# Query squares on ScalarE, the output offset as a TensorE product, and mask maxima from plain rows in a cross-attention kernel

## What was changed

The query's bank is now read twice by ScalarE: once for `q_t`, once with Square for `squares`; GpSimd no longer squares, and the bank is freed after the second. GpSimd no longer adds `bias_tile` either. VectorE splits the offset once into two half-precision rows, scaled by 64, and each `project` starts with one product of a matrix of 1/64 with these rows, 512 columns wide, upon which the projection accumulates. The mask maximum is no longer taken per batch from the transposed mask, 16 times 512 columns, but from the mask's own rows, loaded in four parts of 128 x 1024 and reduced in the half steps of batches 4, 7, 10 and 13.

```diff
--- before.py
+++ after.py
@@ -520,6 +520,7 @@
 LIMIT = 33.0
 FILL = 54.0
 LIFT = 512.0
+MASK_CHECKS = (4, 7, 10, 13)
 GROUPS_X = ((0,), (1, 2), (3, 4, 5), (6, 7, 8, 9, 10), (11, 12, 13, 14, 15))
 X_LOAD = tuple(b if b < 4 else 2 + b // 2 for b in range(B))
 X_LOADS = X_LOAD[-1] + 1
@@ -632,14 +633,18 @@
         key_bias_of = st.sb("key_bias_of", [P, KC, 2], F32)
         value_bias = st.sb("value_bias", [P, KC], F32)
         bias_wide = st.sb("bias_wide", [P, KC, P], F32)
+        bias_halves = st.sb("bias_halves", [32, 2, D], F16)
+        bias_parts = st.sb("bias_parts", [32, D], F16)
+        mask_rows = st.sb("mask_rows", [P, B * S * KEYS // P // 4], F32)
         masks = [mask[:, 0], mask[:, 1], mask2[:, :]]
         loaded = {k: st.sem(f"loaded_{k}") for k in ("keys", "key_bias", "query", "wv", "bias", "wo")}
         x_loaded = [st.sem(f"x_loaded{n}") for n in range(X_LOADS)]
+        mask_rows_loaded = st.sem("mask_rows_loaded")
         mask_loaded = [st.sem(f"mask_loaded{n}") for n in range(3)]
         s = {k: st.sem(k) for k in (
-            "zeroed", "blocks", "bias_wide", "biased", "key_bias_of", "task", "out", "normed", "scores", "masked",
+            "zeroed", "blocks", "bias_wide", "bias_high", "bias_low", "bias_parts", "key_bias_of", "task", "out", "normed", "scores", "masked",
             "filled", "exp", "values", "sums", "ln", "recip", "heads", "residual", "steps", "var", "logged", "std", "terms",
-            "squared", "mask_peak", "out_dve", "stored", "spilled")}
+            "q_t", "mask_peak", "out_dve", "stored", "spilled")}
         ps = g.psum
         ps_s = ps[:, 0:4, :]
         ps_v, ps_u = ps[:, 4, :], ps[:, 5, :]
@@ -688,9 +693,14 @@
                 load_mask(2)
                 for b in range(4, B):
                     load_x(b)
+                mask_parts = io["mask0"].rearrange("(c p r) k -> c p (r k)", p=P, c=4)
+                sp.dma_start(mask_rows[:, :], mask_parts[0]).then_inc(mask_rows_loaded, 16)
                 for b in range(3, B):
                     sp.wait_ge(s["masked"], 4 * (b - 2))
-                    sp.wait_ge(s["mask_peak"], b - 2)
+                    if b - 2 in MASK_CHECKS[:3]:
+                        c = MASK_CHECKS.index(b - 2)
+                        sp.wait_ge(s["mask_peak"], c + 1)
+                        sp.dma_start(mask_rows[:, :], mask_parts[c + 1]).then_inc(mask_rows_loaded, 16)
                     load_mask(b)
                     if b in (6, 7):
                         c = b - 6
@@ -704,9 +714,10 @@
 
             @block.gpsimd
             def _(pool):
+                nc.gpsimd.memset(g.ones_rows[:, :], 1.0 / WS).then_inc(s["zeroed"], 1)
                 nc.gpsimd.memset(g.ones_blocks[:, :], 0.0).then_inc(s["zeroed"], 1)
                 nc.gpsimd.memset(vbd[:, :, :, :], 0.0).then_inc(s["zeroed"], 1)
-                pool.wait_ge(s["zeroed"], 2)
+                pool.wait_ge(s["zeroed"], 3)
                 for e in range(2):
                     nc.gpsimd.memset(g.ones_blocks[KEYS * e:KEYS * (e + 1), HD * e:HD * (e + 1)], 1.0).then_inc(s["blocks"], 1)
                     pool.wait_ge(s["blocks"], e + 1)
@@ -722,21 +733,8 @@
 
                 def residual(n, half):
                     wait_out(pool, "project", n, half)
-                    pool.wait_ge(s["biased"], n + 1)
                     rows = g.res[:, TPB * n + 2 * half:TPB * n + 2 * half + 2, :]
                     nc.gpsimd.tensor_tensor(rows, rows, y[:, half], ALU.add).then_inc(s["residual"], 1)
-
-                def square_queries(n, m):
-                    wait_out(pool, "query", n, m)
-                    if m == 0 and n % 2 == 0 and n >= 4:
-                        wait_task(pool, "query_norms", n // 2 - 2)
-                    nc.gpsimd.tensor_tensor(squares[:, n % 4, m], q_t[:, m], q_t[:, m], ALU.mult).then_inc(s["squared"], 1)
-
-                def add_bias(b):
-                    rows = g.res[:, TPB * b:TPB * (b + 1), :]
-                    pool.wait_ge(s["normed"], TPB * (b + 1))
-                    pool.wait_ge(s["out_dve"], outs_by(TASK[("bias",)], True) + 1)
-                    nc.gpsimd.tensor_tensor(rows, rows, bc(g.bias_tile[:, :], 1, TPB), ALU.add).then_inc(s["biased"], 1)
 
                 norm(0, range(TPB))
                 norm(1, range(TPB))
@@ -746,10 +744,6 @@
                             residual(n - 2, half)
                         if n + 2 < B:
                             norm(n + 2, (0, 1) if half == 0 else (2, 3))
-                        if n < B:
-                            square_queries(n, half)
-                    if n < B:
-                        add_bias(n)
 
             @block.tensor
             def _(pe):
@@ -794,11 +788,13 @@
                 def project(n, half):
                     b = bank()
                     pe.wait_ge(s["heads"], 2 * n + 2)
+                    pe.wait_ge(s["bias_parts"], 2)
+                    nc.tensor.matmul(ps[:, b, :], g.ones_rows[:, :], bc(bias_parts[:, :], 1, 2), start=True, stop=False)
                     for t in range(2):
                         out = ps[:, b, D * t:D * (t + 1)]
                         q = P * (2 * half + t)
                         for k in range(KC):
-                            last = nc.tensor.matmul(out, heads_t[:, n % 2, k, q:q + P], wo[:, k, :], start=(k == 0), stop=(k == KC - 1))
+                            last = nc.tensor.matmul(out, heads_t[:, n % 2, k, q:q + P], wo[:, k, :], start=False, stop=(t == 1 and k == KC - 1))
                     last.then_inc(s["task"], 1)
 
                 def bias():
@@ -818,7 +814,7 @@
 
                 def scores(h):
                     n, m = divmod(h, 2)
-                    wait_out(pe, "query", n, m)
+                    pe.wait_ge(s["q_t"], h + 1)
                     wait_out(pe, "keys", m, n // (B // 2))
                     if h:
                         pe.wait_ge(s["masked"], 2 * h)
@@ -885,7 +881,7 @@
                         wait_out(pe, "keys", 1, n // 3)
                         norms(k_squares)
                     if n >= 2 and n % 2 == 0:
-                        pe.wait_ge(s["squared"], 2 * n)
+                        wait_out(pe, "query", n - 1, 1)
                         norms(squares[:, (n - 2) % 4], squares[:, (n - 1) % 4])
 
             @block.scalar
@@ -922,9 +918,10 @@
 
                 def query(n, m):
                     b = bank()
-                    if n:
-                        act.wait_ge(s["squared"], 2 * (n - 1) + m + 1)
-                    nc.scalar.activation(q_t[:, m], ps[:, b, :], ACT.Identity, bias=g.query_bias[:, m:m + 1]).then_inc(s["out"], 1)
+                    nc.scalar.activation(q_t[:, m], ps[:, b, :], ACT.Identity, bias=g.query_bias[:, m:m + 1]).then_inc(s["q_t"], 1)
+                    if m == 0 and n % 2 == 0 and n >= 4:
+                        wait_task(act, "query_norms", n // 2 - 2)
+                    nc.scalar.activation(squares[:, n % 4, m], ps[:, b, :], ACT.Square, bias=g.query_bias[:, m:m + 1]).then_inc(s["out"], 1)
 
                 def project(n, half):
                     b = bank()
@@ -952,7 +949,7 @@
                     keys(m, 0)
                 act.wait_ge(s["var"], 1)
                 roots(nc, act, g, tiles_of(0), 1, s["logged"], s["std"])
-                act.wait_ge(s["zeroed"], 2)
+                act.wait_ge(s["zeroed"], 3)
                 value_rows(0)
                 value_rows(1)
                 turn(0, 0)
@@ -1060,8 +1057,22 @@
                                 dve.wait_ge(s["task"], w + 1)
                                 nc.vector.tensor_tensor(g.bias_tile[:, :], g.bias_tile[:, :], ps[:, 6 + w % 2, 0:D],
                                                         ALU.add).then_inc(s["out_dve"], 1)
-                            if half == 0:
-                                nc.vector.tensor_reduce(g.mask_peak[:, n:n + 1], masks[n % 3], AX.X, ALU.max,
+                                dve.wait_ge(s["out_dve"], 1)
+                                rows = g.bias_tile[0:32, :]
+                                nc.vector.tensor_scalar(bias_halves[:, 0], rows, WS, None, ALU.mult).then_inc(s["bias_high"], 1)
+                                dve.wait_ge(s["bias_high"], 1)
+                                nc.vector.scalar_tensor_tensor(bias_halves[:, 1], rows, WS, bias_halves[:, 0], ALU.mult,
+                                                               ALU.subtract).then_inc(s["bias_low"], 1)
+                                nc.vector.tensor_scalar(bias_parts[:, :], bias_halves[:, 0], g.ident32[0:32, 0:1], None,
+                                                        ALU.mult).then_inc(s["bias_parts"], 1)
+                                dve.wait_ge(s["bias_low"], 1)
+                                dve.wait_ge(s["bias_parts"], 1)
+                                nc.vector.scalar_tensor_tensor(bias_parts[:, :], bias_halves[:, 1], g.ident32[0:32, 1:2], bias_parts[:, :],
```

(7 more changed lines are left out.)

## The program it belongs to

```python
q = split_heads(layernorm(x) @ Wq + bq)      # 16 heads of 16
k = split_heads(ctx @ Wk + bk)
v = split_heads(ctx @ Wv + bv)
score = einsum('bhqd,bhkd->bhqk', q, k) / sqrt(16)
score = score * mask                         # mask: 16 x 1 x 512 x 64, float32
score = where(score == 0, -1e9, score)
x = x + merge(softmax(score) @ v) @ Wo + bo
```

## The kernel as it stood

| | before |
|---|---|
| time, median of 3 runs | 875.1 us |
| the profiled execution | 876.05 us, span of its slowest core 874.3 us |
| spans of the 8 cores | 867.4 to 874.3 us |
| granted TensorE clock, mean of each core | 0.906 to 0.917 |
| busy, whole span: PE / DVE / ACT / POOL | 641.2 / 690.6 / 484.7 / 297.0 us |
| first attention | to 317 us |

### Profiler output for the unedited kernel

One profiled execution on the slowest core, in us unless ns is written; L12 is line 12 of the kernel. 1 busy time (PEld: TensorE's weight loads), 2 busy tenths in 40 slices (PEclk: granted clock), 3 DMA queues, 4 the chain that ended last, 5 costly groups with the idle time before them and its releaser, 6 DMA issues. The chain is left out here.

```text
span 874.3 us, 11043 instructions; the slowest of 8 cores (867.4 to 874.3 us)
## 1 busy us (share of the span) xinstructions
PE 641.2 (73%) x3704; PEld 338.2 (39%) x3704; DVE 690.6 (79%) x1133; ACT 484.7 (55%) x681; POOL 297.0 (34%) x252
## 2 busy tenths in 40 slices
PE   2788988999999734655666652993539926999995
PEld 1333343434444322222232231642417723665653
DVE  1698999998888959999999993676447463888886
ACT  2356665666666524968899983672235433444331
POOL 2537467576775558999100002000010200000000
PEclk9699999999999976999999995996859957999999
DMA  6930110000005043222000000001010003111102
GB/s 164 287 97 13 37 37 13 25 13 13 25 13 192 2 138 103 73 73 85 24 1 0 1 1 24 1 1 52 19 24 1 1 1 109 55 38 54 55 1 49
DMA packets 30928, 41.83 MB, mean 48 GB/s; under 512 B 4369, under 2 KB 25234, under 8 KB 30610
## 3 DMA queue, kind: packets, MB, share of 16 engines
q1 hardware_dynamic: 30674, 40.54, 15.3%
q0 software_dynamic: 192, 0.52, 0.2%
HBM read 26.37 MB, written 14.68 MB: 47 GB/s over the span
## 5 line engine op out<-in xcount | busy, mean ns | idle before, releaser
L1572 PE MATMUL psum<-w_gu,ffn_in_h 128*128 128x512 f16 x384 | 97.3, 392 | 62.0 <-ACT ffn_in_h L1658 44.6
L1668 ACT ACTIVATE ffn_x<-psum 128x1536 f16<-128x1536 f32 x64 | 93.9, 1468 | 25.2 <-DVE ffn_in_fold L1805 22.6
L2293 PE MATMUL psum<-res,moe_w 128*128 128x512 f16 x408 | 95.7, 386 | 16.4 <-DVE moe_w L2343 16.4
L1043 DVE SCALAR_TENSOR_TENSOR wide<-wide 128x1024 f32<-128x1024 f32 x64 | 94.8, 1482 | 2.2
L1572 PEld LDWEIGHTS psum<-w_gu,ffn_in_h 128*128 128x128 f16 x384 | 33.2, 100 | 117.7 <-ACT ffn_in_h L1658 52.2
L1492 POOL TENSOR_SCALAR res<-res,rstd,shift 128x256 f32<-128x256 f32 x64 | 77.8, 1230 | 0.2 <-DVE shift L210 0.2
L801 PE MATMUL psum<-front_wo,wide 128*128 128x256 f32 x256 | 63.8, 392 | 11.2 <-ACT wide L921 10.7
L947 ACT ACTIVATE wide<-wide 128x1024 f32<-128x1024 f32 x64 | 65.4, 1057 | 7.6 <-DVE wide L1043 7.2
L727 POOL TENSOR_TENSOR res<-res,front_y 128x512 f32<-128x512 f32 x32 | 42.7, 1333 | 79.3 <-ACT front_y L933 79.3
L720 POOL TENSOR_SCALAR wide<-res,rstd,shift 128x256 f32<-128x256 f32 x64 | 52.8, 834 | 47.1 <-DVE shift L561 47.1
L790 PE MATMUL psum<-wide,front_wq 128*128 128x512 f32 x128 | 66.7, 646 | 1.3 <-ACT wide L921 0.8
(11 more groups left out here) (300 smaller groups left out, 1268.6 us busy)
## 6 DMA issues: line engine op xcount, KB each, us to landing
res<-x SPq DMA_DIRECT2D x16, 512.0 KB, 10.4
h_spill<-res SPq DMA_DIRECT2D x32, 256.0 KB, 2.3
moe_raw<-expert_cols SPq DMA_DIRECT2D x17, 384.0 KB, 3.1
wide<-mask0T SPq DMA_DIRECT2D x22, 128.0 KB, 2.7
k_spill<-keys SPq DMA_DIRECT2D x1, 2048.0 KB, 7.0
v_spill<-values SPq DMA_DIRECT2D x1, 2048.0 KB, 13.5
front_mask<-mask0T SPq DMA_DIRECT2D x10, 128.0 KB, 2.7
front_ctx_t<-ctx_T SPq DMA_DIRECT2D x1, 1024.0 KB, 8.2
```

The lines of the kernel that those rows point to most:

```text
L1043: nc.vector.scalar_tensor_tensor(t, t, 0.0, t, ALU.is_equal, ALU.subtract).then_inc(s["filled"], 1)
L1572: last = nc.tensor.matmul(g.psum[:, 3 * j + b, :], h16[:, n % 2, k, j, :], w_gu[:, 0, k, S * b:S * (b + 1)], start=(k == 0), stop=(k == KC ...
L1668: nc.scalar.activation(x[:, n % 2, j, GATE:UP + 1, :].rearrange("p m n -> p (m n)"), banks, ACT.Abs, scale=1.0 / WS)
L2293: last = nc.tensor.matmul(g.psum[:, 2 * (u % 2) + q, :], w[:, x % WBUF, a, at:at + INTER], h_t[:, b, k, c * S:(c + 1) * S], start=(k == 0 ...
```

## On the chip

The edit cost 0.67% of the run time.

| | before | after |
|---|---|---|
| time, median (4 runs each, same chip) | 874.63 us (873.68 to 875.39) | 880.17 us (879.59 to 881.72) |
| ratio, 95% interval | | 1.0067 (1.0049 to 1.0084) |
| the profiled execution / span of its slowest core | 876.05 / 874.3 us | 879.59 / 877.8 us |
| busy PE / DVE / ACT / POOL | 641.2 / 690.6 / 484.7 / 297.0 us | 653.0 / 668.2 / 504.2 / 205.4 us |
| end of the first attention, median of 8 cores | 317.5 us | 321.4 us |

The kernel became slower by 5.5 us, although VectorE lost 22 us of busy time and GpSimd 92. TensorE gained 12. The end of the first attention is taken as the start of the next stage's first table load on ScalarE, on every core of a profiled execution. It moved by 3.9 us; the two profiled executions differ by 3.5 us.

What follows compares the result with a forecast made beforehand. VectorE and TensorE were taken to share the bound in the first attention. VectorE's relief of -7 us, products of +4 and another -1 for ScalarE's wait and masks gave 871.0 us, range 865.5 to 877.5.

Steps and rivals of the forecast that it cites:

- the products' share on the path: TensorE, first attention: of 32 products, the 16 or so after 180 us and two in the tail cost about 4 us.
- The count: TensorE: 16 or so products after 180 us and two in the tail charged; the early ones fit into idle time.
- The price: TensorE: each product of 512 half-precision columns takes 0.216 us, from twelve of that size in 2.59 us.
- five small instructions: VectorE: the offset's preparation, set with four wide maxima against 10.8 us of removed maxima, leaving 4 to 5 us.
- VectorE's relief: First attention, VectorE-bound part, roughly to 180 us: about 2 us directly and about 5 us indirectly, together 7 us.
- 2 us for the maxima: VectorE-bound part, roughly to 180 us: its share of the 4 to 5 us left after the maxima change.
- 5 for contention: Second mask instruction on VectorE: less contention with GpSimd gains 0.37 us per half step, some 15 half steps, about 5 us.
- two thirds: Share of the second mask instruction's 280 ns excess, taken for contention with GpSimd, that was assumed to go.
- The further 1 us for ScalarE's wait and the masks: ScalarE loses its wait for GpSimd's squares and masks are released sooner: another -1 us.
- The rival named beforehand: ScalarE's squares delay the scores-to-heads chain 0.2 us each, TensorE-bound part, no contention relieved: about 880 us; slower overall: 0.20.

## Review

### Why the prediction was wrong

It forecast 871.0 us (865.5 to 877.5), 4 us faster; the kernel takes 880.17, 5.5 us slower (1.0067 of before, 1.0049 to 1.0084). **The main cause is the offset product on TensorE**, one of 512 half-precision columns for each of 32 projections. With only these products left out of the changed kernel, the first attention ends at 312.8 us in place of 321.4, 8.6 us earlier, and the kernel takes 0.9968 of before (0.9915 to 1.0021). With the offset part alone put into the kernel before (the products and VectorE's preparation of their rows in, GpSimd's addition out), it takes 1.0071 (1.0047 to 1.0095), the whole loss.

**The step that failed: the products' share on the path, "about 4 us"; it is 8.6.** The prediction took 0.216 us each, counted the 16 or so after 180 us and two in the tail, and let the early ones fit into TensorE's idle time. Both factors were short.

- The count. TensorE was read as having room early on, from a window (140 to 180 us, busy 34.53 us of 40) in which VectorE was full. Most of that room goes as soon as VectorE is relieved: TensorE was only waiting for it, and in the kernel without products it is busy 37.32 us of 40 there. A half step is the work on 8 heads of one batch; there are 32. The comparison of the changed kernel with and without its products gives 1.6 us in half steps 3 to 8, 1.5 in 8 to 15, 5.1 in 15 to 31 and 0.4 in the tail. So 3.1 us stand where nothing was charged. From 3 to 8 each product costs its full 0.31 us: TensorE set the pace there already, with VectorE busy 35.71 us of 40 between 60 and 100 us, and relieving VectorE left these half steps at 46.4 us (before 46.5). From 8 to 15, seven products would be 2.2 us and 1.5 showed; VectorE stayed full in part of that stretch (39.41 us of 40 from 100 to 140), so there some of the idle time was probably real.
- The price. The price of 0.216 us came from a row of like products behind one another. Here the product stands between single-precision ones and takes 0.31 us from start to start. Where the prediction did charge them, the products cost 5.5 us in place of 4. With each product made twice, the first took 0.22 and the one in front of the projection 0.31, and the kernel took 888.10 us.

The Trainium skill (TensorE: Matmul & The Clock Gate, Back-to-back issue gap) gives about 216 ns as the isolated gap of a product of 512 columns and about 131 ns for a sustained stream of weight loads and products. The 0.22 us of the doubled product agrees with the first and not with the second, and the 0.09 us in front of the single-precision projection come on top of it in this trace.

**A term that was missing: the beginning, 2.2 us.** The split of the offset into two half-precision rows was counted as "five small instructions" (they are four) in VectorE's total. They stand in the first half steps, where VectorE is on the path: 42.45 to 44.39 us in the trace after. Half step 3 starts at 58.0 us in place of 55.8; with the offset back on GpSimd it starts at 56.0, with the offset change alone at 58.2, and with only the products left out still at 58.0, so it isn't the products. On one core of each, VectorE's next instruction starts 2.3 us after the addition that completes the offset with the split, and 0.3 us after it without.

**What held in size, in part by luck: VectorE's relief, forecast at 7 us.** The guess was 2 us for the maxima and 5 for contention, over some 15 half steps. With the products left out, half steps 8 to 15 take 59.1 us in place of 63.5 and the tail 20.6 in place of 22.9: 6.7 us together, and 6.9 with 0.2 from 3 to 8, of 20 us of busy time taken from VectorE. But only seven half steps gained, each 0.63 us, which is more than was assumed, and 2.3 us came in the tail, where no relief was counted; the two errors met. The contention with GpSimd was right in kind and larger than assumed: not two thirds but nearly all of the excess went (1482 to 1232 ns over 64 instructions). The 2 us for the maxima did not show: with the mask change alone, half steps 8 to 15 take 63.4 us in place of 63.5. The split between the sources of contention was not predicted. With the squares alone moved, the instruction got longer, 1618 ns; with the offset alone moved, it took 1360.

**The further 1 us for ScalarE's wait and the masks did not show.** The mask part alone takes 1.0000 of before (0.9990 to 1.0010). The squares alone take 1.0019 (1.0001 to 1.0036), and their cost is not ScalarE's time over 31 half steps: half step 31 starts at 294.7 us against 294.5. The extra 1.3 us stand in the tail. There a mask instruction of 3.30 us begins just behind GpSimd's addition, but before the change two such instructions were held up in its place, and the pair grew by only 0.33 us. What makes up the other 1 us isn't shown. **The rival named beforehand**, that 0.2 us of each square would reach the chain from scores to heads, gave 880 us, the right number by the wrong way: with the squares alone moved, half steps 15 to 31 take 128.7 us, as before.

In the stage's end the parts are +2.2 (beginning) - 6.9 (VectorE) + 8.6 (products) = +3.9 us. They add up by construction, as the first two are read from the kernel without products against before, and the last from the changed kernel against it. The two profiled executions differ by 3.5 us, and the medians of the timed runs by 5.5, with an interval from 4.3 to 7.3. The 1 to 2 us between aren't located by any run here.

### What to carry to other kernels

Idle time of a second engine in a stretch that another engine limits is no free room when the same change relieves that other engine: estimate the period after the relief first, and charge the new work against that. Where two engines are both above nine tenths busy in neighbouring stretches, taking work off one and putting less work onto the other can still lose: here 20 us less of VectorE bought 6.9, and 32 short products on TensorE cost 8.6. Price a new product by its start-to-start time in the company it will have, and look at the first steps of a pipeline separately, where here a once-only preparation of 2 us was nearly fully on the path.

### What the runs showed of the hardware

- A half-precision product of 512 columns takes 0.22 us before another of its kind and 0.31 us before a single-precision product (both at the full granted clock, 2.4 GHz, 1.00 in these windows).
- Removing one of two competitors on GpSimd made the contention worse. VectorE's fill (the second mask instruction, two SBUF inputs, 1024 columns) took 1482 ns in the mean with both the squares and the addition on GpSimd, 1618 with the addition alone (1598 to 1619 over the cores), 1360 with the squares alone, and 1232 with neither. Single pairs show the form: in three of them the fill that started second ended 1.08 to 1.09 us after GpSimd's instruction had ended, and an addition that began behind a fill took 3.33 us in place of 2.36. The Trainium skill (SBUF — State Buffer, Who interferes with whom) says that a VectorE instruction with two SBUF inputs contends with a GpSimd instruction that reads SBUF, as its second input comes through the shared read interface, and that the issue order decides who blocks; these traces agree, with 3.30 us behind an addition of 2.36, and an addition of 3.33 us behind VectorE.
- So the phase between two engines matters as much as their load: taking 37 us of squares off GpSimd lengthened the mean by 136 ns, and with the mask change alone, which takes work off VectorE, it rose too, to between 1492 and 1525 ns over the cores.
